# A gated expert network on one core: eight more weight units in pairs of seven products, and a weight sum moved to adding transfers

## The edit

Eight of the sixteen units of layer 2's third task step now go in four pairs of seven products as well, in banks `gps0`, `gps1`, `main0`, `main1`, with mixed inputs built during the tower units ahead of the step. The gated sums of that step are reordered: one operation per pair, the others behind the pairs and into the following tower units. In every pair, the old and the new, one of the four sums of weight blocks is made by a transfer that adds (`accum_op`), issued by GpSimd, and in the shared step the first sum of the first pair is made so too. The order of sums, mixed inputs and evacuations in the shared step changes; the gathers for the second half start later, in the last task step; and loops over task steps on ScalarE and VectorE are written out. The diff is cut to its core.

```diff
-PAIRED, PLAIN = 5, 4
+PAIRED, PLAIN, TPAIRED, PAIRED_TASK = 5, 4, 4, 2
 PRODUCTS, RING = 7, 4
 COLS, QUART = N // 2, KT // 2 * P
-CHAIN_ACT, CHAIN_DVE, SUMS = 4, 2, 4
+CHAIN_ACT, CHAIN_DVE = 4, 2
+A_DONE, B_DONE = (1, 2, 4, 6), (3, 5, 7, 8)
+Pairs = namedtuple("Pairs", "r h U E count m0 shared banks mixes tmps mix_at")
...
+        def pairs_of(h, t=None):
+            U0, e0 = places(h)[1], h * EUNITS
+            m0 = h * (PAIRED + TPAIRED)
+            tmps = (prod[:, :, :], eo_b[:, 0:2, :])
+            if t is None:
+                first, second = x_mix_a, x_mix_b
+                mixes = (mixed(first, 1), mixed(first, 0), mixed(second, 1), mixed(second, 0))
+                return Pairs(2 * h, h, U0 + U_SH1, e0 + (T + 1) * STEP, PAIRED, m0, True, tuple(top), mixes, tmps,
+                             {1: 1, 2: 2, 4: 3, 6: 4})
+            first, second = x_mix_b, x_mix_0
+            mixes = (mixed(first, 0), mixed(first, 1), mixed(second, 0), mixed(second, 1))
+            return Pairs(2 * h + 1, h, U0 + U_T1N + (t - 1) * (STEP + MT1), e0 + (T + 2 + t) * STEP, TPAIRED,
+                         m0 + PAIRED, False, (gps[0], gps[1], main[0], main[1]), mixes, tmps,
+                         {1: 1, 2: 2, 4: 4, 6: 3})
...
-        def quad_source(off, g):
...
+        def quad_source(R, g):
             n, i = divmod(g, PRODUCTS)
-            return w_sum[:, :] if i == 1 else raw_quad(off, n, (0, None, 0, 1, 2, 1, 3)[i])
-        def sums_before(h, g):
+            return w_sum[:, :] if i in (1, 2) else raw_quad(R, n, (0, None, None, 1, 2, 1, 3)[i])
+        def by_pool(R, n):
+            return R.shared and n == 0
+        def q1_ready(R, n):
+            if by_pool(R, n):
+                return first_q1, 16 * (R.h + 1)
+            return sum_q1, R.m0 + n + 1 - (R.h + 1)
...
+            def first_sum_of(R):
+                a21, a22 = raw_quad(R, 0, 2), raw_quad(R, 0, 3)
+                if R.m0:
+                    pool.wait_ge(sum_q4, R.m0)
+                    pool.wait_ge(quad_lo, R.m0 * (PRODUCTS - 1))
+                for load in raw_loads(R, 0):
+                    pool.wait_ge(*load)
+                pool.dma_start(w_sum[:, :], a21).then_inc(sum_begun, 16)
+                pool.wait_ge(sum_begun, 16 * (R.h + 1))
+                pool.dma_start(w_sum[:, :], a22, accum_op=ALU.add).then_inc(first_q1, 16)
+            def third_sums(R):
+                for n in range(R.count):
+                    if by_pool(R, n):
+                        first_sum_of(R)
+                    else:
+                        pool.wait_ge(*q1_ready(R, n))
+                    pool.dma_start(raw_quad(R, n, 2), raw_quad(R, n, 0), accum_op=ALU.add).then_inc(sum_q3, 16)
             for h in range(HALVES):
+                if h:
+                    third_sums(pairs_of(0))
+                    third_sums(pairs_of(0, PAIRED_TASK))
...
+            def paired_task(R, S):
+                U, E = R.U, R.E
+                expert(0, U, E, S=S)
+                for u in range(1, PLAIN):
+                    expert(u % 2, U + u, E + u)
+                for g in range(R.count * PRODUCTS):
+                    product(R, g)
+                last = R.m0 + R.count
+                u = PLAIN + 2 * R.count
+                pe.wait_ge(evac_done, E + u - 2)
+                pe.wait_ge(chained, CHAIN_ACT * last)
+                pe.wait_ge(joined, CHAIN_DVE * last)
+                unit(main[0], 0, U + u)
+                expert(1, U + u + 1, E + u + 1)
+                expert(0, U + u + 2, E + u + 2)
+                expert(1, U + u + 3, E + u + 3, last=True)
...
+            def paired_task(R, t, off, dest, bias):
+                U, V = R.U, R.U // RAW
+                for j in (1, 2):
+                    act.wait_ge(unit_done, U + j)
+                    split_hi((j + 1) % 2, (off + j + 1) % RAW, V + (off + j + 1) // RAW)
+                    dest_wait(dest, j - 1)
+                    evacuate(main[(j - 1) % 2][:, :], dest(j - 1), bias(j - 1))
+                quad(R, 0)
+                quad(R, 1)
+                dest_wait(dest, 2)
+                evacuate(main[0][:, :], dest(2), bias(2))
+                quad(R, 2)
+                quad(R, 3)
+                dest_wait(dest, 3)
+                evacuate(main[1][:, :], dest(3), bias(3))
+                u = PLAIN + 2 * R.count
+                def ahead():
+                    act.wait_ge(*done_product(R, R.count * PRODUCTS - 3))
+                    split_hi(0, (off + u) % RAW, V + (off + u) // RAW)
+                pairs(R, lambda u: task_tile(t, u), bias, dest, ahead)
+                act.wait_ge(unit_done, U + u)
+                split_hi(1, (off + u + 1) % RAW, V + (off + u + 1) // RAW)
+                for j in (u + 1, u + 2):
+                    act.wait_ge(unit_done, U + j)
+                    split_hi((j + 1) % 2, (off + j + 1) % RAW, V + (off + j + 1) // RAW)
+                    dest_wait(dest, j - 1)
+                    evacuate(main[(j - 1) % 2][:, :], dest(j - 1), bias(j - 1))
...
+            def first_sum(R, n):
+                m = R.m0 + n
+                if m:
+                    dve.wait_ge(sum_q4, m)
+                for load in raw_loads(R, n):
+                    dve.wait_ge(*load)
+                nc.vector.tensor_tensor(w_sum[:, :], raw_quad(R, n, 2), raw_quad(R, n, 3), ALU.add).then_inc(sum_q1, 1)
+            def second_sum(R, n):
+                quads_read(R, n, 1)
+                nc.vector.tensor_tensor(w_sum[:, :], w_sum[:, :], raw_quad(R, n, 0), ALU.add).then_inc(sum_q2, 1)
+            def fourth_sum(R, n):
+                quads_read(R, n, 3)
+                dve.wait_ge(sum_q2, R.m0 + n + 1)
+                a12 = raw_quad(R, n, 1)
+                nc.vector.tensor_tensor(a12, a12, w_sum[:, :], ALU.add).then_inc(sum_q4, 1)
...
+            def pairs(R, dst, then=lambda n, i: None):
+                for n in range(R.count):
+                    m, u = R.m0 + n, PLAIN + 2 * n
+                    C, B = pair_bank(R, n, C_BANK), pair_bank(R, n, B_BANK)
+                    for i in range(PRODUCTS):
+                        g = n * PRODUCTS + i
+                        if i == 4:
+                            dve.wait_ge(*done_product(R, g))
+                            dve.wait_ge(chained, CHAIN_ACT * m + 2)
+                            part = dst(u + 1)[:, COLS:N]
+                            nc.vector.tensor_tensor(part, part, B, ALU.subtract).then_inc(joined, 1)
+                        if i == 5:
+                            dve.wait_ge(*done_product(R, g))
+                            part = dst(u)[:, COLS:N]
+                            nc.vector.tensor_tensor(part, part, C, ALU.add).then_inc(joined, 1)
+                        if i == 0 and n:
+                            fourth_sum(R, n)
+                        if i == 1 and n + 1 < R.count:
+                            first_sum(R, n + 1)
+                        if g + RING < R.count * PRODUCTS:
+                            quad_lo_part(R, g + RING)
+                        if i == 4 and n + 1 < R.count:
+                            second_sum(R, n + 1)
+                        then(n, i)
...
+                mix_of(R, 1, T * KT)
+                mix_rest(R, 1)
+                mix_rest(R, 2)
+                mix_of(R, 2, T * KT)
+                quad_lo_part(R, 0)
+                quad_lo_part(R, 1)
+                second_sum(R, 0)
+                mix_of(R, 3, T * KT)
+                quad_lo_part(R, 2)
+                quad_lo_part(R, 3)
+                mix_rest(R, 3)
+                fourth_sum(R, 0)
+                pairs(R, lambda u: eo_sh[:, u, :], lambda n, i: mix_rest(R, 4) if (n, i) == (0, 1) else None)
...
+            def mixes_at_tower(R, t, Pn, j):
+                if j == 1:
+                    dve.wait_ge(pair_done, Pn + 8)
+                    mix_of(R, 0, t * KT)
+                if j == 2:
+                    mix_of(R, 1, t * KT)
+                    mix_rest(R, 1)
+                    mix_of(R, 2, t * KT)
+                    mix_rest(R, 2)
+                if j == 5:
+                    mix_of(R, 3, t * KT)
+            def paired_task(R, t, off, ops):
+                U, V = R.U, R.U // RAW
+                split_lo(U + 2, 0, (off + 2) % RAW, V + (off + 2) // RAW)
+                mix_rest(R, 4)
+                mix_rest(R, 3)
+                split_lo(U + 3, 1, (off + 3) % RAW, V + (off + 3) // RAW)
+                first_sum(R, 0)
+                dve.wait_ge(mix_lo, 4 * R.r + 4)
+                first = ops[0](0)
+                run(first[:2])
+                quad_lo_part(R, 0)
+                quad_lo_part(R, 1)
+                second_sum(R, 0)
+                run(first[2:])
+                quad_lo_part(R, 2)
+                quad_lo_part(R, 3)
+                fourth_sum(R, 0)
+                queue = ops[0](1)
+                u = PLAIN + 2 * R.count
+                def then(n, i):
+                    if i == 0:
+                        queue.pop(0)()
```

(153 more changed lines are left out.)

258 lines of the change are left out of this document (110 added, 148 removed).

## What the kernel has to compute

```python
def _ple_layer(x, W, b, Gw, Gb, Gsw=None, Gsb=None):
    xe = x[:, EXPERT_IN_IDX, :]                      # experts 2t, 2t+1 read task t; 8, 9 the shared input
    eo = jax.nn.relu(jnp.einsum('bed,edh->beh', xe, W) + b)
    gates = jax.nn.softmax(jnp.einsum('btd,tdk->btk', x[:, :T, :], Gw) + Gb, axis=-1)
    task_out = jnp.einsum('btk,btkh->bth', gates, eo[:, SEL, :])   # own two experts and 8, 9
    if Gsw is None:
        return task_out
    gs = jax.nn.softmax(x[:, T, :] @ Gsw + Gsb, axis=-1)
    shared_out = jnp.einsum('be,beh->bh', gs, eo)
    return jnp.concatenate([task_out, shared_out[:, None, :]], axis=1)

e = jnp.stack([tbl_0[ids[:, 0]], ..., tbl_4[ids[:, 4]]], axis=1)
h = _ple_layer(e, W0, b0, G0w, G0b, Gs0w, Gs0b)
z = _ple_layer(h, W1, b1, G1w, G1b).reshape(B, -1)
h = jnp.maximum(jnp.concatenate([z, dense_ctx], axis=1) @ W_top1 + b_top1, 0.0)
h = jnp.maximum(h @ W_top2 + b_top2, 0.0)
y = h @ W_top3
```

## The kernel as it stood

| | before |
|---|---|
| median of 3 runs | 1979.91 us |
| the profiled execution's own time | 1980.11 us |
| span of its profile | 1978.1 us |
| TensorE matmuls busy | 1969.5 us (100%), 9272 instructions |
| weight loads of TensorE | 1625.7 us (82%) |
| VectorE busy | 1424.3 us (72%) |
| ScalarE busy | 737.0 us (37%) |
| GpSimd busy | 169.8 us (9%) |
| TensorE's share of the chain that ended last | 97% |

### Its profile

How to read it: one execution, slowest core, us unless ns; L and a number is a source line. 1 busy time by engine, 2 the same in 40 slices (tenths; PEclk the granted TensorE clock), 3 DMA queues, 4 the chain that set the end, 5 groups by cost and what they waited for, 6 DMA issues and landing times.

```text
span 1978.1 us, 26350 instructions
## 1 busy us (share of the span) xinstructions
PE 1969.5 (100%) x9272; PEld 1625.7 (82%) x9272; DVE 1424.3 (72%) x1462; ACT 737.0 (37%) x1022; POOL 169.8 (9%) x152
## 2 busy tenths in 40 slices
PE   9999999999999999999999999999999999999999
PEld 7878878888888888888878788788888888888887
DVE  6488988899656765667555888898996666556564
ACT  3333233335533233333434233323355333433333
POOL 5630000000030002122033000000000000000000
PEclk9999999999999999999999999999999999999999
DMA  6543423322342334343244423334222323232321
GB/s 228 171 156 109 130 96 130 128 96 90 107 154 96 117 97 150 105 150 118 97 146 134 133 94 129 101 117 135 99 81 101 126 88 126 96 117 96 117 96 43
DMA packets 68534, 232.36 MB, mean 117 GB/s; under 512 B 9332, under 2 KB 10748, under 8 KB 68456
## 3 DMA queue, kind: packets, MB, share of 16 engines
q1 hardware_dynamic: 60520, 210.16, 32.1%
q0 software_dynamic: 7488, 20.98, 3.3%
q10 hardware_dynamic: 448, 0.24, 0.0%
HBM read 230.27 MB, written 1.08 MB: 117 GB/s over the span
## 4 chain that ended last, share of the span: by engine, by line
PE 97%; DVE 1%; issue 1%; ACT 1%; DMA 0%; POOL 0%; DVEq 0%; ACTq 0%
PE main L452 27%; PE main L454 27%; PE main L453 27%; PE top L585 5%; PE top L454 3%; PE top L453 3%; PE top L452 3%; PE gps L505 1%; PE gps L517 1%; DMA eo_sh<-in_tbl,idx 0%; DVE w_lo L1419 0%; DVE x_mix_b L1483 0%; ACT w_hi L780 0%; DVE raw L1433 0%; PE gps L492 0%
## 5 line engine op out<-in xcount | busy, mean ns | idle before, releaser
L452 PE MATMUL main<-act_hi,w_hi 128*128 128x512 f32 (+1 forms) x2408 | 938.7, 390 | 2.0 <-DVE w_lo L1172 2.0
L454 PE MATMUL main<-act_hi,w_lo 128*128 128x512 f32 (+1 forms) x2408 | 937.1, 389 | 0.0
L453 PE MATMUL main<-act_lo,w_hi 128*128 128x512 f32 (+1 forms) x2408 | 937.1, 389 | 0.0
L780 ACT ACTIVATE w_hi<-raw 128x1024 fp32r<-128x1024 f32 x336 | 354.4, 1055 | 1117.5 <-PE main L454 1012.6
L1172 DVE TENSOR_TENSOR w_lo<-raw,w_hi 128x1024 fp32r<-128x1024 f32 x336 | 408.8, 1217 | 480.7 <-ACT w_hi L780 479.2
L452 PEld LDWEIGHTS main<-act_hi,w_hi 128*128 128x128 f32 x2408 | 452.3, 188 | 103.6 <-issue 9.2
L454 PEld LDWEIGHTS main<-act_hi,w_lo 128*128 128x128 f32 x2408 | 452.3, 188 | 93.4
L453 PEld LDWEIGHTS main<-act_lo,w_hi 128*128 128x128 f32 x2408 | 452.3, 188 | 93.3
L1297 DVE TENSOR_TENSOR slots<-slots,prod 128x1024 f32<-128x1024 f32 (+2 forms) x202 | 245.1, 1213 | 5.9
L443 POOL DMA_INDIRECT slots<-in_tbl,idx x144 | 165.2, 1147 | 893.4 <-DVE act_lo L1184 604.5
L1184 DVE TENSOR_TENSOR act_lo<-slots,act_hi 128x512 fp32r<-128x512 f32 x216 | 132.8, 684 | 0.5 <-ACT act_hi L1003 0.3
(11 more groups left out here) (128 smaller groups left out, 1004.5 us busy)
## 6 DMA issues: line engine op xcount, KB each, us to landing
raw<-in_w SPq DMA_DIRECT2D x304, 512.0 KB, 3.4
gate_b<-tasks_dram SPq DMA_DIRECT2D x32, 512.0 KB, 5.4
raw<-in_w_top SPq DMA_DIRECT2D x32, 512.0 KB, 3.3
raw<-in_w_first SPq DMA_DIRECT2D x16, 512.0 KB, 3.9
gate_b<-tasks_dram SPq DMA_DIRECT2D x16, 256.0 KB, 5.1
slots<-in_tbl,idx POOLq DMA_INDIRECT x144, 3.3
gate_b<-gates_dram SPq DMA_DIRECT2D x2, 512.0 KB, 4.1
raw<-in_w_top SPq DMA_DIRECT2D x4, 256.0 KB, 2.5
```

Source lines behind the costliest of these rows:

```text
L452: nc.tensor.matmul(dst, lhs_hi, rhs_hi, start=start, stop=False)
L453: nc.tensor.matmul(dst, lhs_hi, rhs_lo, start=False, stop=False)
L454: return nc.tensor.matmul(dst, lhs_lo, rhs_hi, start=False, stop=stop)
L780: nc.scalar.activation(w_hi[0:parts, slot, 0:cols], raw[0:parts, rawslot, 0:cols], ACT.Copy)\
```

## Forecast, written ahead of the run

TensorE was taken to bound the kernel where the change acts. The terms, 6.4 + 1.5 - 2.0 = 5.9 us less than 1979.9 us, gave 1974.0 us, with a range of 1970.5 to 1980.0 us.

## Measured

About level: a run takes 0.41% less time than it did.

The changed kernel takes 1971.68 us (median of 6, 1971.53 to 1971.91) against 1979.94 us for the kernel before beside it (median of 6, 1979.42 to 1980.14): 8.26 us less, a ratio of 0.9959 with a 95% interval of 0.9948 to 0.9969.

The account below looks back on a forecast made before the run.

Parts of the forecast that it names:

- First term: New pairs in the third task step: eight over two halves, each 10.08 us instead of 10.88 us, 6.4 us less.
- Second term: Shared step's products: the new order may remove 2.4 us of waits behind weight splits and an evacuation; 1.5 us counted.
- Third term: New step's end and start: up to 0.5 us of waiting at each in each half, about 2 us given back.
- The way to the slower side: Weight sums by adding transfers land late: 18 pairs each wait 1 us, giving 1992 us; thought unlikely, slower overall 0.10.

## Looking back

### Why the prediction held, and where its steps missed

**The outcome and its cause.** 8.26 us less, from two places. The four new pairs in each half save 5.2 us: with the third task step in plain units again, and all else as changed, the kernel took 1976.84 us against 1971.68 us. The shared step's new order, with its adding transfers, saves 3.0 us without them (1979.83 us before beside that 1976.84 us): 1.27 us in each half on the plain units ahead of the products, 0.13 us on the products, 2.8 us by the stages. The main cause there is one low split of weights that VectorE now makes earlier. Order and transfers need each other: with all sums on VectorE the new order still won 1.26 us on the plain units of the first half, but lost 0.89 us on its products (52.62 us against 51.73 us before).

The forecast was 1974.0 us, 5.9 us less: the way was right, the size short by 2.3 us, and two of its three terms were off. That the range of 1970.5 to 1980.0 us held the time is in part luck, as errors offset one another: 1.2 us too much was counted on waits of the products, 0.9 us too much as given back, and 2.5 us came from a wait that was left out.

**First term, each of eight pairs 0.80 us shorter in seven products than in plain units (10.08 us against 10.88 us), 6.4 us: right.** TensorE set the pace throughout the new step. Its half-wide matmuls started 0.12 us apart, 84 of them to a pair, so 10.08 us a pair; the 28 products took 40.78 us where four times 10.08 us is 40.32 us, and the 0.46 us over is the wait at their end.

**Second term, 1.5 us from waits among the shared step's products: its rows were misread, and the waits did not go.** The forecast added 1.4 us behind a weight split and 1.0 us behind an evacuation, and counted 1.5 us of these 2.4 us as won by the new order. The waits of the two parts of TensorE in the kernel before show that this is one gap, product five of the first pair in each half, seen twice: by the weight loader (0.68 us, behind the split) and by the matmuls (0.51 us, behind the evacuation).

```profile
488.40 0.30 PEld L585 LDWEIGHTS top<-x_mix_b,w_hi 128*128 128x128 f32 x2 [0.68 <-ACT w_hi L836]
```

```profile
488.43 0.47 PE L585 MATMUL top<-x_mix_b,w_hi 128*128 128x256 f32 x2 [0.51 <-ACT eo_sh L896]
```

What a gap costs is read from the starts, against the pace of 0.12 us. This one cost 0.75 us in each half, the slower start of the next matmul included. Product seven started late as well, though the matmuls' list of waits has nothing for it: 0.25 us late and 0.07 us more at the next start, 0.32 us in all.

```profile
491.26 0.28 PE L585 MATMUL top<-act_hi,w_lo 128*128 128x256 f32 x1
491.63 0.47 PE L585 MATMUL top<-x_mix_b,w_hi 128*128 128x256 f32 x2
491.94 0.28 PE L585 MATMUL top<-x_mix_b,w_lo 128*128 128x256 f32 x1
```

So there was enough to win: the five pairs took 51.73 us in each half where five times 10.08 us is 50.40 us, 1.33 us over. The step that failed is that the new order would remove it. It left 1.20 us over (51.60 us): by the starts, product three, which lost 0.15 us before, now loses nothing and product five 0.48 us, but product seven, now behind the joining subtraction, 0.63 us. The term brought 0.26 us in two halves.

What the shared step did win was a wait that the forecast left out, though the list of TensorE's waits had it in its first line (2.0 us behind the low split `w_lo`): the plain units stood 1.0 us in each half for a low split that VectorE made behind two operations on mixed inputs. Timeline of VectorE in the kernel before; the split is the second of these lines, and TensorE went on at 476.11 us:

```profile
473.62 1.22 DVE L1483 TENSOR_TENSOR x_mix_a<-prod,x_mix_a 128x1024 fp32r<-128x1024 f32 x1
474.75 1.22 DVE L1172 TENSOR_TENSOR w_lo<-raw,w_hi 128x1024 fp32r<-128x1024 f32 x1
```

In the changed kernel that split runs at 472.16 us. With it alone put back, the kernel took 1974.05 us, TensorE waited the 0.99 us again, and the plain units were 1.27 us longer in the half, as before.

**Third term, 2.0 us given back at the ends and starts of the new step: half of it.** The end was forecast at up to 0.5 us in each half, as an addition that joins the last pair and then the low split of the next weights stand against product seven. It cost 0.54 us: 0.46 us up to the first plain matmul, and 0.08 us in that one's slower restart. The mechanism was the one named, with sizes inside that were off and offset one another: product seven started at 807.78 us, the addition 0.20 us later, the split 0.34 us after the addition's start (0.69 us was forecast), and the first plain matmul 0.14 us behind the split's end at 809.54 us. The start cost nothing: the first product followed the last plain matmul at once. Nor did the gated sums moved behind the pairs: the four units there took 21.84 us, against 21.76 us for four at 5.44 us, and the 0.08 us over is that restart. The new step got 2.66 us shorter in each half, 5.3 us in all, so about 1.1 us of the 6.4 us went back.

**The way to the slower side, adding transfers that land too late, did not come.** The forecast gave the third sum of a pair about 8.6 us, the time of six products. Those transfers landed in 3.6 us (median of 18); the longest, 8.0 and 6.3 us, belong to the first shared pair of each half, issued right behind another adding transfer and 11 us ahead of that pair's first product, and none of the other 16 took over 5.4 us. The Trainium skill, page "DMA: Bandwidth & Descriptors", section "Anatomy of one DMA — SWDGE (gpsimd) path", puts a transfer at about 2.0 us plus its bytes over 436e3 a us; that is an estimate of 2.6 us for 256 KB, and the trace's 3.6 us decides. What the prediction didn't price is what the transfers bring: with all sums on VectorE the kernel took 1974.24 us, with transfers for the first shared pair only 1972.89 us. They bring it in the first pair or two of the shared step, where VectorE has mixed inputs, splits and sums all at once ahead of the subtraction that product seven waits for. In the new step's window VectorE was busy 70.84 of 84.38 us, and without any transfer the step took 84.41 us in the first half and 84.53 us in the second.

**What stays open.** The two parts of the shared step's gain were each undone alone (2.4 us and 2.6 us lost), never together, so how they add was not measured. That the low split behind the last new pair could go ahead of the joining addition was not tried either; it would be worth at most the 0.54 us in each half. Why a recorded wait costs TensorE more than its recorded length was not tested.

### What to carry to other kernels

When the bound engine is near 100% busy, list each of its remaining waits by time and by place before summing: its weight loader and its matmuls show one gap twice, under two releasers, and what a gap costs is read from the starts of the matmuls around it. Then ask of each wait what the releasing engine did just before; an operation that feeds the next unit belongs ahead of one that feeds something later. Moving one such operation back cost 2.4 us here, where eight pairs of units in seven products won 5.2 us. Work moved off an engine pays only where that engine is the one waited for: with 16 sums of 0.69 us put back on VectorE the kernel lost 1.21 us, and 1.19 us of it stand in the two stretches where one of these sums comes ahead of a subtraction that TensorE waits for.

### What the runs showed of the hardware

Half the columns is not half the time here. A 128 x 512 matmul started every 0.227 us, a 128 x 256 one every 0.12 us and not 0.113 us, so that seven products cost 10.08 us and not 9.5 us; four pairs at that pace save 3.2 us and not the 5.4 us that an eighth of 43.5 us would be. In the products the weight loader was busy 50.45 of 51.60 us (98%), in the plain task step 72.12 of 87.04 us (83%). The Trainium skill, page "TensorE: Matmul & The Clock Gate", section "LDWEIGHTS (loading the stationary operand)", gives the weight load of 128 columns as columns over 1.2 in ns, an estimate of 107 ns, or 9.0 us for the 84 of a pair; the starts 0.12 us apart are longer, and the measurement decides. Whether the loader alone sets the 0.12 us was not tried.

A wait cost TensorE more here than the idle time in its record. By the starts around it, the recorded 0.99 us ahead of the plain unit cost 1.23 us, 0.51 us at product five 0.75 us, 0.41 us at product seven of the changed kernel 0.63 us, and 0.30 us at the end of the new step 0.54 us: each time 0.22 to 0.24 us more, of which 0.07 or 0.08 us lie between the first matmul behind the wait and the second.
